# A four-layer attention kernel on one core: alternating the side layers, and taking scales and gate off TensorE

## The chip, the cores and the metric

One NeuronCore of a Trainium2 chip runs the whole program. The metric is device time in microseconds, median of several executions. The engines are TensorE (PE; its weight loads are PEld in the profile), VectorE (DVE), ScalarE (ACT), GpSimd (POOL) and SyncE (SP), which here only issues DMAs.

## The reference

Input x is [8, 512, 128] in float32. Four residual layers follow each other:

```
x = x + attn_a(layernorm(x))   # 16 heads of 8; per position a softmax over the 16 heads (h by t), not over positions
x = x + ffn(layernorm(x))      # 8 heads of 64, full softmax attention over the 512 positions,
                               # each head's output (plus bias bo) weighted by a gate: sigmoid(x @ Ws), top 3 of 8 kept
x = x + attn_b(layernorm(x))   # 16 heads of 8; causal linear attention over 8 buckets of 64 positions,
                               # q softmaxed over the 8 features, k = exp(k)
x = x + ffn(layernorm(x))      # same weights as above
```

So each of the 8 batch items passes through a, ffn, b, ffn. The ffn is by far the largest part and runs 16 times.

## The kernel before, in words

Everything is one hand-written program per engine, with semaphores between them. The ffn passes are numbered n = 0 to 15 ("periods"). A period has 32 units u: 8 heads by 4 tiles of 128 query rows. A unit is: two fp32r matmuls into one of three `scores` banks (`scores_step`, L1409), the row maximum on DVE (`max_step`), exp with row sum on ACT (`exp_step`), four 128x128 transposes on PE (`turn_step`), a copy back on ACT (`move_step`). Each engine's instruction stream is written out unit by unit, and everything else is put in at fixed slots of that stream (the tables from L244 on): an engine meets its slots strictly in this order.

What is placed in those slots:

- "misc" work, through one PSUM bank `misc`: the projections q, k (for a pair of heads) and v of the ffn as three fp32r matmuls of high and low parts (`split_product`), the transposed input `xt`, the gate's `logits`, the transposed gate `gate_t`, and `scale0` to `scale3`. The bank passes from task to task, so a task waits for the copy of the one before it.
- The probabilities are not normalised. After a pair of heads is through P*V (`pv_step`, into the one bank `heads_out`), `out_step` (L1016) multiplies by `scale_t` = gate times 1/row sum, laid out [128 (head, feature), 512 positions]. That tile is made by a reciprocal on DVE (`recip_step`), a product broadcast to 128x512 on POOL (`scale_step`, L620), four PE transposes (L1396) and an ACT copy (L733).
- `wo_step`: the output projection, fp32, started by gate times bias (`gate_t` by `bo`, L1452).
- One side layer at a time, a or b, of a later batch item. A side job begins in the second half of one period (its "head") and ends in the first half of the next (its "tail"). For layer a POOL makes eight 128x2048 products per item, which DVE reduces; layer b needs little of either.

The order of the side jobs is a0 to a7, then b0 to b7, and the ffn passes follow in the same order (job n is pass n). Periods 1 to 5 have a-work in tail and head, period 6 turns from a to b, periods 7 to 13 have b-work in both. Loops run over periods 1 to 5 and 7 to 13; periods 0, 6, 14, 15 are written out once. `x_all` holds 16 slots, so that b writes beside a.

SP places rows of q and k for the scores by SBUF-to-SBUF DMAs, eight a pair (`place_rows`, L514), and waits in its program order for each.

## Time and profile before

| | |
|---|---|
| median of 3 runs | 1212.51 us (1211.49 to 1212.54) |
| the profiled execution | 1212.49 us, of which the span of the instructions is 1210.7 us |
| TensorE | busy 1112.8 us, 92% of the span |
| VectorE | busy 856.8 us, 71% |
| ScalarE | busy 848.5 us, 70% |
| GpSimd | busy 445.4 us, 37% |
| DMA packets | 56597, 88.85 MB |

Busy time counts an instruction from its start to its end. Matmuls overlap: a single 128-column matmul is drawn 0.27 us long, but four in a row take 0.60 us, so each after the first takes 0.11 us. Lengths of rows "xN" are read in that way below. Periods begin in the trace at the copy of q1's high part (slot 0 on ACT): 206.8, 278.6, ... for a-periods, 706.0, 776.2, ... for b-periods.

### The profile page before, as it was taken

The page shows a single profiled execution, that of the slowest core. Times are in us where ns is not written, and L with a number is a line of the kernel's source. Part 1 is how long each engine was busy: PE and PEld are TensorE (multiplying, and loading weights), DVE is VectorE, ACT ScalarE, POOL GpSimd, SP SyncE. Part 2 cuts the span into 40 slices and gives each one's busy share as a digit, 9 for nine tenths or more (in the row PEclk, how much of TensorE's full clock was granted, in tenths as well). Part 3 has the DMA queues.
Part 4 walks back from the last instruction along what each step waited for, and adds up shares of the span by engine and source line. Part 5 has one row for each costly group of instructions (what it writes and reads, how often), then busy time and mean ns, then how long its engine had stood idle before and what let it go on. Part 6 is the DMA issues. An engine that isn't in the chain of part 4 may idle for free.

```text
span 1210.7 us, 21089 instructions
## 1 busy us (share of the span) xinstructions
PE 1112.8 (92%) x6568; PEld 783.7 (65%) x6568; DVE 856.8 (71%) x1663; ACT 848.5 (70%) x2002; POOL 445.4 (37%) x280
## 2 busy tenths in 40 slices
PE   3258999898999989899999999999999999999998
PEld 1145567575766757566776777677677767767675
DVE  7898886969779696986656666665666657565543
ACT  4056776767678677767868786886868688686774
POOL 7754955838386593840212112021211202121100
PEclk8579999999999999999999999999999999999999
DMA  4013232233233133233323332332343233234340
GB/s 122 0 44 82 49 88 69 62 87 80 57 80 84 46 87 87 52 79 87 74 58 87 87 72 58 95 82 56 87 95 81 51 93 87 54 85 96 88 96 10
DMA packets 56597, 88.85 MB, mean 73 GB/s; under 512 B 8552, under 2 KB 15216, under 8 KB 56560
## 3 DMA queue, kind: packets, MB, share of 16 engines
q1 hardware_dynamic: 56560, 88.38, 31.0%
q8 instruction: 20, 0.33, 0.1%
q14 instruction: 17, 0.14, 0.0%
HBM read 3.68 MB, written 2.10 MB: 5 GB/s over the span
## 4 chain that ended last, share of the span: by engine, by line
PE 70%; DVE 18%; issue 5%; ACT 4%; POOL 1%; DVEq 0%; DMA 0%; ACTq 0%; POOLq 0%
PE heads_out L1441 15%; PE turned L1426 14%; PE scores L1418 8%; PE scores L1419 7%; PE side L1454 4%; DVE neg_max L1008 4%; DVE a_s L1060 4%; PE misc L1369 3%; PE misc L1371 3%; PE misc L1370 3%; PE side L1477 3%; DVE s_o L1094 3%; ACT probs L764 2%; PE misc L1396 1%; PE side L1465 1%
## 5 line engine op out<-in xcount | busy, mean ns | idle before, releaser
L1008 DVE TENSOR_REDUCE neg_max<-scores 128x1 f32<-128x512 f32 x512 | 343.8, 680 | 139.3 <-PE scores L1419 139.2
L764 ACT ACTIVATE probs<-scores,neg_max 128x512 f32<-128x512 f32 x512 | 356.4, 696 | 69.5 <-DVE neg_max L1008 68.1
L770 ACT ACTIVATE probs_t<-turned 128x512 f32<-128x512 f32 x512 | 308.3, 602 | 93.3 <-PE turned L1426 90.9
L1426 PE MATMUL turned<-ident,probs 128*128 128x128 f32 x2048 | 312.6, 275 | 23.6 <-ACT probs L764 22.3
L1426 PEld LDWEIGHTS turned<-ident,probs 128*128 128x128 f32 x2048 | 247.9, 141 | 93.7 <-ACT probs L764 45.9
L624 POOL TENSOR_TENSOR scale_w<-gate,recip 128x512 f32<-128x512 f32 x63 | 65.9, 1046 | 543.5 <-DVE recip L1013 426.4
L1418 PE MATMUL scores<-k_lo,q_rows 128*128 128x512 f32 x512 | 259.1, 506 | 6.0 <-DVE k_lo L975 5.1
L1441 PE MATMUL heads_out<-probs_t,v_sb 128*64 128x512 f32 x1008 | 230.2, 598 | 0.0
L1419 PE MATMUL scores<-k_twice,q_rows 128*128 128x512 f32 x512 | 203.5, 398 | 0.0
L1441 PEld LDWEIGHTS heads_out<-probs_t,v_sb 128*64 128x64 f32 x1008 | 66.8, 136 | 117.8 <-issue 116.0
L1418 PEld LDWEIGHTS scores<-k_lo,q_rows 128*128 128x128 f32 x512 | 97.8, 191 | 68.5 <-issue 55.4
L490 POOL TENSOR_TENSOR a_prod<-a_p,s_qkv 128x2048 f32<-128x2048 f32 x27 | 125.7, 4671 | 15.8 <-DVE s_o L1094 14.6
L483 POOL TENSOR_TENSOR a_prod<-s_qkv 128x2048 f32<-128x2048 f32 x26 | 121.2, 4671 | 27.5 <-DVE a_s L1060 16.7
L764 ACT ACTIVATION_READ_ACCUMULATOR probs<-scores,neg_max 128x1 f32 x512 | 108.1, 211 | 0.0
L1419 PEld LDWEIGHTS scores<-k_twice,q_rows 128*128 128x128 f32 x512 | 98.7, 193 | 7.9
L1019 DVE TENSOR_TENSOR out_t<-heads_out,scale_t 128x512 f32<-128x512 f32 x63 | 43.0, 683 | 60.4 <-PE heads_out L1441 60.4
L1094 DVE TENSOR_REDUCE s_o<-a_prod 128x64 f32<-128x1024 f32 (+1 forms) x55 | 73.5, 1336 | 0.0
L1060 DVE TENSOR_REDUCE a_s<-a_prod 128x128 f32<-128x1024 f32 (+1 forms) x54 | 71.6, 1326 | 0.0
L738 ACT ACTIVATE q_hi<-misc 128x512 fp32r<-128x512 f32 x63 | 37.6, 596 | 40.0 <-PE misc L1371 40.0
L733 ACT ACTIVATE scale_t<-misc 128x512 f32<-128x512 f32 x64 | 37.9, 592 | 39.5 <-PE misc L1396 39.5
L975 DVE TENSOR_TENSOR q_lo<-misc,q_hi 128x512 fp32r<-128x512 f32 x63 | 43.4, 689 | 29.5 <-ACT q_hi L738 28.6
L1454 PE MATMUL side<-wo,out_t 128*128 128x128 f32 x480 | 63.4, 275 | 0.0
(194 smaller groups left out, 1524.7 us busy)
## 6 DMA issues: line engine op xcount, KB each, us to landing
q_rows<-q_hi SPq DMA_DIRECT2D x126, 256.0 KB, 3.7
k_twice<-k_hi SPq DMA_DIRECT2D x252, 128.0 KB, 2.8
q_rows<-q_lo SPq DMA_DIRECT2D x126, 128.0 KB, 3.7
out_dram<-x_all SPq DMA_DIRECT2D x7, 256.0 KB, 2.5
x_all<-in_L_attn_a_x_dram SPq DMA_DIRECT2D x2, 256.0 KB, 3.2
probs_t<-in_L_ffn_Wkv_dram SPq DMA_DIRECT2D x1, 512.0 KB
probs_t<-in_L_ffn_Wq_dram SPq DMA_DIRECT2D x1, 256.0 KB
wo<-in_L_ffn_Wo_dram SPq DMA_DIRECT2D x1, 256.0 KB
```

What stands on the lines that cost most here:

```text
L483: return engine.tensor_tensor(dst.rearrange("p (h t d) -> p h t d", h=AH, t=AH), q.to_broadcast([P, AH, AH, AD]), k.to_broadcast([P, AH, A ...
L490: return engine.tensor_tensor(dst.rearrange("p (h d t) -> p h d t", h=AH, d=AD), w.to_broadcast([P, AH, AD, AH]), v.to_broadcast([P, AH, A ...
L764: nc.scalar.activation(probs[:, u % 4, :], scores[u % 3][:, :], ACT.Exp, bias=neg_max[:, u:u + 1], accum_out=row_sum[:, u:u + 1]).then_inc ...
L770: nc.scalar.activation(probs_t[:, h % 4, :, t * P:(t + 1) * P], turned[u % 2][:, :].rearrange("p (c q) -> p c q", c=NT), ACT.Copy)\
L1008: nc.vector.tensor_reduce(neg_max[:, u:u + 1], scores[u % 3][:, :], AX.X, ALU.max, negate=True)\
L1060: ins = nc.vector.reduce_sum(a_s[:, t * AH:(t + 1) * AH, :][:, heads, :], src.rearrange("p (h t d) -> p h t d", h=AH, t=AH)[:, heads, :, : ...
L1094: ins = nc.vector.reduce_sum(s_o[:, t, :].rearrange("p (h d) -> p h d", h=AH)[:, heads, :], src.rearrange("p (h d t) -> p h d t", h=AH, d= ...
L1418: nc.tensor.matmul(dst, q_rows[:, p % 2, a, 1, q], k_lo[:, p % 2, :], start=True, stop=False)
L1419: nc.tensor.matmul(dst, q_rows[:, p % 2, a, 0, q], k_twice[:, p % 2, a, :], start=False, stop=True).then_inc(scores_ready, 1)
L1426: last = nc.tensor.transpose(tile_of(turned[u % 2], c), probs[:, u % 4, c * P:(c + 1) * P], ident[:, :])
L1441: last = nc.tensor.matmul(heads_out[a * FD:(a + 1) * FD, :], v_sb[:, c, h * FD:(h + 1) * FD], probs_t[:, h % 4, c, :], start=(c == 0), sto ...
L1454: last = nc.tensor.matmul(tile_of(side, t), out_t[:, p, t * P:(t + 1) * P], wo[:, p, :], start=False, stop=(p == NP - 1))
```

## The change

The loops are gone; all 16 periods are written out. The jobs come in a new order: a0 to a3, then b0, a4, b1, a5, b2, a6, b3, a7, then b4 to b7. Three slot tables replace the one, chosen by what a period carries: FIRST_PLACES (periods 0, 1, 3, 5, 7, 9), SECOND_PLACES (a-tail with b-head: 2, 4, 6, 8, 10), THIRD_PLACES (11 to 15). `x_all` is updated in place.

Scales: DVE forms the reciprocals, the product gate times reciprocal for only 8 values a row, and a transpose of a 128x128 tile in blocks of 32 by 32; SP sends the eight interesting rows of it to DRAM in two DMAs and reads them back in one, each row copied to 64 partitions. POOL's product, the PE transposes and the ACT copy go (kept for the very last pair alone). The gate takes the same way, DVE transpose and four DMAs, split into high and low parts of fp32r, so that gate times bias is one fp32r matmul with the bias in three parts. The logits take two matmuls a tile in place of three, and b's qkv projection becomes a split product of fp32r in place of one fp32 matmul. In layer a, POOL takes over the subtraction of the maximum and the normalising from DVE, and for two of the eight products it adds the two halves, so that DVE reduces half as much.

```
+        FIRST_PLACES = Places(
+            misc={0: "q1", 2: "k1", 5: "v0", 6: "v1", 7: "v2", 8: "v3", 9: "q2", 11: "k2", 16: "q3", 18: "k3", 21: "xt+", 22: "logits+", 23: "q0+", 25: "k0+"},
+            pv={4: "3-", 13: "0", 19: "1", 27: "2"}, scale={0: "3-", 11: "0", 17: "1", 23: "2"}, out={7: "3-", 17: "0", 20: "1", 31: "2"},
+            wo={14: (0, 1), 15: (2, 3)}, wo_add=15, gate=(5, 10), marks=10,
+            place_gate=19, norm=13, rstd=11, xn=17, store=13)
+        SECOND_PLACES = Places(
+            misc={0: "q1", 2: "k1", 5: "v0", 6: "v1", 7: "v2", 8: "v3", 9: "q2", 11: "k2", 14: "q3", 17: "k3", 19: "xt+", 22: "logits+", 25: "q0+", 26: "k0+"},
+            pv={3: "3-", 13: "0", 19: "1", 27: "2"}, scale={2: "3-", 14: "0", 16: "1", 25: "2"}, out={10: "3-", 18: "0", 24: "1", 29: "2"},
...
+        THIRD_PLACES = Places(
+            misc={0: "q1", 2: "k1", 4: "v0", 5: "v1", 8: "v2", 9: "v3", 10: "q2", 11: "k2", 15: "q3", 17: "k3", 20: "xt+", 23: "logits+", 24: "q0+", 26: "k0+"},
+            pv={2: "3-", 11: "0", 19: "1", 27: "2"}, scale={3: "3-", 12: "0", 20: "1", 23: "2"}, out={10: "3-", 16: "0", 23: "1", 28: "2"},
...
+        JOBS = [("a", m) for m in range(B // 2)]
+        for m in range(B - B // 2):
+            JOBS += [("b", m), ("a", m + B // 2)]
+        JOBS += [("b", m) for m in range(B - B // 2, B)]
...
+            def scale_out(n, p):
+                k = n * NP + p
+                sp.wait_ge(scale_turned_ready, k + 1)
+                if k >= 2:
+                    sp.wait_ge(scale_t_ready[p % 2], 16 * (k // 2))
+                for a in range(2):
+                    sp.dma_start(scale_rows[p % 2, a].rearrange("(i c) -> i c", i=QUADRANTS),
+                                 scale_turned[a:P:QUADRANT, p % 2, :]).then_inc(scale_rows_ready, 16)
+            def scale_in(n, p):
+                k = n * NP + p
+                sp.wait_ge(scale_rows_ready, 32 * (k + 1))
+                if k >= 2:
+                    sp.wait_ge(heads_scaled, k - 1)
+                src = scale_rows[p % 2]
+                sp.dma_start(scale_t[:, p % 2, :], bass.AP(src.tensor, src.offset, [[T, 2], [0, FD], [1, T]]))\
+                    .then_inc(scale_t_ready[p % 2], 16)
+            def place_gate(n):
+                sp.wait_ge(gate_turned_ready, n + 1)
+                sp.wait_ge(f_x_done, n)
+                for i in range(QUADRANTS):
+                    sp.dma_start(gate_t[0:3 * FH, :].bitcast(fp32)
+                                 .rearrange("p (t i q) -> p t i q", t=NT, i=QUADRANTS)[:, :, i, :],
+                                 gate_turned[i * QUADRANT:i * QUADRANT + 3 * FH, :]
+                                 .rearrange("p (t q) -> p t q", t=NT)).then_inc(gate_t_ready, 16)
...
+            def period(p):                                   # SP's order
+                for u in range(UNITS):
+                    if u - 1 in p.at.scale and runs(p.phase, p.at.scale[u - 1]):
+                        s, pair = seq_of(p.n, p.at.scale[u - 1])
+                        scale_out(s, int(pair))
+                    task = p.at.misc.get(u)
+                    if task and task[0] in "qk" and runs(p.phase, task):
+                        s, name = seq_of(p.n, task)
+                        if name[0] == "q":
+                            place_q(s, int(name[1]))
+                        else:
+                            place_k(s, int(name[1]))
+                    if u - 2 in p.at.scale and runs(p.phase, p.at.scale[u - 2]):
+                        s, pair = seq_of(p.n, p.at.scale[u - 2])
+                        scale_in(s, int(pair))
...
+            def a_subtract(m, g):                            # POOL, like a_normalise
...
+                at = halved_at(m, kind, t)                   # POOL: two of eight products are halved
...
+                nc.gpsimd.tensor_tensor(v[:, :, :, 0:n], v[:, :, :, 0:n], v[:, :, :, n:2 * n], ALU.add)\
+                    .then_inc(a_prod_ready, 1)
...
-            def recip_step(n, p):
+            def scale_step(n, p):                            # DVE
+                k = n * NP + p
                 dve.wait_ge(exp_done, n * UNITS + PAIR * (p + 1))
+                dve.wait_ge(gate_ready, n + 1)
...
                 nc.vector.reciprocal(recip[:, :, :], row_sum[:, PAIR * p:PAIR * (p + 1)]
                                      .rearrange("p (a t) -> p a t", a=2)).then_inc(recip_ready, 1)
+                dve.wait_ge(recip_ready, k + 1)
+                nc.vector.tensor_tensor(scale[:, :, 0:2], gate[:, :, 2 * p:2 * p + 2],
+                                        recip[:, :, :].rearrange("p a t -> p t a"), ALU.mult).then_inc(scale_ready, 1)
...
+                nc.vector.transpose(scale_turned[:, p % 2, :], scale[:, :, :].rearrange("p t c -> p (t c)")).then_inc(scale_turned_ready, 1)
...
+                    links.link(nc.vector.tensor_copy(gate_parts[:, :, 0:3:2, :], gate[:, :, :].rearrange(
+                        "p t (o h) -> p t o h", o=1).to_broadcast([P, NT, 2, FH])))
+                    links.link(nc.vector.tensor_tensor(gate_parts[:, :, 1, :], gate[:, :, :],
+                                                       gate_parts[:, :, 0, :].bitcast(fp32), ALU.subtract))
...
                     for t in range(NT):
-                        last = split_product(misc[:, t * FH:(t + 1) * FH], tile_of(xt_hi, t), tile_of(xt_lo, t),
-                                             ws_hi[:, :], ws_lo[:, :])
-                if name == "gate_t":
-                    pe.wait_ge(gate_ready, s + 1)
-                    for t in range(NT):
-                        last = nc.tensor.transpose(misc[0:FH, t * P:(t + 1) * P], gate[:, t, :], ident[:, :])
-                if name[:5] == "scale":
-                    pe.wait_ge(scale_ready, s * NP + (int(name[5]) + 1))
-                    for t in range(NT):
-                        last = nc.tensor.transpose(tile_of(misc, t),
-                                                   scale_w[:, t, :, :].rearrange("p a d -> p (a d)"), ident[:, :])
+                        dst = misc[:, 2 * t * FH:2 * (t + 1) * FH]
+                        nc.tensor.matmul(dst, tile_of(xt_hi, t), ws_both[:, :, :].rearrange("p k h -> p (k h)"),
+                                         start=True, stop=False)
+                        last = nc.tensor.matmul(dst[:, 0:FH], tile_of(xt_lo, t), ws_both[:, 0, :],
+                                                start=False, stop=True)
...
-                nc.tensor.matmul(tile_of(side, t), gate_t[:, t * P:(t + 1) * P], bo[:, :], start=True, stop=False)
+                nc.tensor.matmul(tile_of(side, t), gate_t[:, t * P:(t + 1) * P], bo_rows[:, :], start=True, stop=False)
...
+                if layer == "b":
...
+                    split_product(side[:, 0:3 * C], tile_of(b_xt_hi, t), tile_of(b_xt_lo, t), b_w_hi[:, :], b_w_lo[:, :])\
+                        .then_inc(side_full, 1)
+                    return
```

## Rows read from the trace of the kernel before

**Rows 1.** Busy time of each engine by period (start:end; us busy, count), clock, DMA share, GB/s
```profile
206.80:278.60 71.80, 67.24 (x394) 46.42 (x393) 59.59 (x108) 52.03 (x123) 45.55 (x18) 1.00 0.31 73
494.00:565.50 71.50, 67.03 (x395) 46.45 (x393) 56.57 (x105) 51.84 (x124) 35.57 (x16) 1.00 0.32 74
706.00:776.20 70.20, 69.78 (x428) 50.07 (x427) 44.43 (x101) 52.94 (x126) 11.53 (x16) 1.00 0.33 78
```

**Rows 2.** The page's chain of work that ended last: shares by engine
```profile
PE 70%; DVE 18%; issue 5%; ACT 4%; POOL 1%; DVEq 0%; DMA 0%; ACTq 0%; POOLq 0%
```

**Rows 3.** Timeline of PE: start, us, line, tile, count
```profile
745.42 0.60 PE L1396 MATMUL misc<-ident,scale_w 128*128 128x128 f32 x4
746.29 0.39 PE L1452 MATMUL side<-bo,gate_t 128*128 128x128 f32 x2
760.24 0.81 PE L1477 MATMUL side<-b_w,s_xt 128*128 128x384 f32 x2
761.46 0.60 PE L1392 MATMUL misc<-ident,gate 128*8 128x128 f32 x4
772.49 0.25 PE L1371 MATMUL misc<-ws_hi,xt_hi 128*128 128x8 f32 x1
772.60 0.25 PE L1369 MATMUL misc<-ws_lo,xt_hi 128*128 128x8 f32 x1
...
755.01 0.40 PE L1370 MATMUL misc<-xt_hi,w_lo 128*128 128x512 f32 x1
755.25 0.39 PE L1371 MATMUL misc<-xt_hi,w_hi 128*128 128x512 f32 x1
```

**Rows 4.** Groups of PE by line: count, busy, mean ns of one, idle before
```profile
L1396 PE MATMUL misc<-ident,scale_w 128*128 128x128 f32 x256 | 38.3, 272 | 0.1
L1477 PE MATMUL side<-b_w,s_xt 128*128 128x384 f32 x64 | 26.0, 488 | 0.0
```

**Rows 5.** Groups of ACT, DVE and POOL, the same columns
```profile
L733 ACT ACTIVATE scale_t<-misc 128x512 f32<-128x512 f32 x64 | 37.9, 592 | 39.5 <-PE misc L1396 39.5
L1060 DVE TENSOR_REDUCE a_s<-a_prod 128x128 f32<-128x1024 f32 (+1 forms) x54 | 71.6, 1326 | 0.0
L931 DVE BATCH_NORM_STATS2 f_stats<-x_all 128x6 f32 (+1 forms) x68 | 14.7, 279 | 0.1
L1013 DVE RECIPROCAL recip<-row_sum 128x8 f32<-128x8 f32 x64 | 12.5, 196 | 13.1 <-ACT probs L764 12.0 <-issue 1.1
L1074 DVE TENSOR_TENSOR a_s<-a_s,a_max 128x512 f32<-128x512 f32 x12 | 10.2, 847 | 0.4
L1107 DVE TENSOR_TENSOR s_o<-s_o,a_rec 128x512 f32<-128x512 f32 x6 | 4.1, 681 | 0.0
L991 DVE SCALAR_TENSOR_TENSOR gate<-g_rank,g_sig 128x32 f32<-128x32 f32 x16 | 3.2, 203 | 0.6
L624 POOL TENSOR_TENSOR scale_w<-gate,recip 128x512 f32<-128x512 f32 x63 | 65.9, 1046 | 543.5 <-DVE recip L1013 426.4
L483 POOL TENSOR_TENSOR a_prod<-s_qkv 128x2048 f32<-128x2048 f32 x26 | 121.2, 4671 | 27.5 <-DVE a_s L1060 16.7
```

**Rows 6.** Waits inside one b-period (776 to 846 us): total, times, longest
```profile
DVE neg_max L1008 <- PE scores L1419: 11.9, 13, 2.4
DVE out_t L1019 <- PE heads_out L1441: 3.8, 1, 3.8
ACT probs L764 <- DVE neg_max L1008: 2.0, 4, 0.6
```

**Rows 7.** DMA issues by line: KB each, median us from issue to landing
```profile
q_rows<-q_hi SPq DMA_DIRECT2D x126, 256.0 KB, 3.7
out_dram<-x_all SPq DMA_DIRECT2D x2, 128.0 KB, 1.9
```

**Rows 8.** SP's own time at its issues of a k placement (timeline)
```profile
760.63 0.46 SPq L530 DMA_DIRECT2D k_twice<-k_hi  x1
761.13 0.60 SPq L531 DMA_DIRECT2D k_twice<-k_hi  x1
```

More of the change, by code:

```diff
@@ L273, in bass_hybrid_attention_ffn_kernel @@
-        G_SIDE_RSTD, G_SCORES, G_VALUES = 12, (18, 22, 22, 23), (24, 29, 34, 34)
-        G_REST_VALUES = (32, 36, 36, 39)
-        G_MASKS = (34, 34, 35, 37, 39, 39, 39)
+        @dataclass
+        class Places:
+            misc: dict
+            pv: dict
+            scale: dict
+            out: dict
+            wo: dict
+            wo_add: int
+            gate: tuple
+            marks: int
+            place_gate: int
+            norm: int
+            rstd: int
+            xn: int
+            store: int
@@ L546, in _ @@
+            for p in ALL_PERIODS:
+                period(p)
             for g, (first, cols) in enumerate(HALVES):
@@ L833, in period @@
                 for u in range(UNITS):
+                    if u == G_SPLIT - 1 and p.phase == "first":
+                        nc.scalar.activation(bo_hi[0:FH, :], raw_bo[0:FH, :], ACT.Copy).then_inc(bo_split, 1)
                     side_slot(p, "tail", p.tail, p.tail_m, u - 1 + UNITS)
@@ L870, in _ @@
             side_ot("start", 0)
-            for task in ORDER["start"]:
+            for task in START_MISC:
                 misc_step("start", -1, task)
@@ L1598, in tail @@
                     last_wo(g, (NP - 2,))
-                misc_step("tail", PERIODS, "scale3-")
+                misc_claim(PERIODS, "scale3-")
+                pe.wait_ge(last_scale_ready, 1)
+                for t in range(NT):
+                    last = nc.tensor.transpose(tile_of(misc, t), last_scale[:, t, :, :].rearrange("p a d -> p (a d)"),
+                                               ident[:, :])
+                last.then_inc(misc_full, 1)
                 last_heads(1)
```

564 lines of the change are left out of this document (304 added, 260 removed).

## The prediction, made before the changed kernel was timed

> **What bounds the kernel now.** I read the periods first, then the chain, then the groups. By period [rows 1] TensorE is the limit: in a b-period it is busy 69.78 of 70.20 us, in an a-period 67.24 of 71.80 us, at a clock of 1.00 in both, which is its full 2.4 GHz level. So a b-period has 0.4 us without PE and an a-period 4.6 us. DVE (59.6 us of 71.8) and POOL (45.6 us) are well loaded in a-periods and idle a lot in b-periods (44.4 and 11.5 of 70.2 us). The chain of work that ended last agrees: 70% of it is PE, 18% DVE, 4% ACT [rows 2]. DVE's waits in a b-period are for PE: 11.9 us for scores and 3.8 us at `out_t`, where P*V stands just ahead, while ACT waits for DVE only 2.0 us [rows 6]. What is taken off PE therefore shortens a period nearly one to one, until another engine or a latency takes over; and an a-period can give back up to 4.2 us more. One unit is 70.2 / 32 = 2.2 us.
>
> **The change part by part: PE.** Four 128-column transposes take 0.60 us and one is drawn 0.27, so each adds 0.11 [rows 3, 4].
> - Scales: 63 of the 64 groups of four go: 252 x 0.11 = 27.7 us, by the finer (0.60 - 0.272) / 3 = 0.109, 27.5 us.
> - Gate transposes: 16 groups of four [rows 3]: 64 x 0.109 = 7.0 us.
> - Gate by bias: an fp32 matmul is two rows, 0.39 us for two, so 0.112 each, 0.224 a tile [rows 3]. The fp32r form with few columns starts one every 0.11 us (772.49 to 772.60), and 512 columns every 0.24 (755.01 to 755.25). For 128 columns I take 0.112: the rows of 8 columns already take that, so it is the weight load and not the columns. Saving 0.112 x 64 tiles = 7.2 us. Bounds: nothing saved if it took 0.224, 7.2 at best.
> - Logits: 12 matmuls of 0.11 a period become 8: 4 x 0.112 x 16 = 7.2 us.
> - b's qkv: 0.81 us for the two rows of one tile, one being 0.488 long, so each adds 0.323 and a tile takes 0.647 [rows 3, 4]. Three fp32r passes of 384 columns: 512 columns take 0.24; less 128 columns at 1/2.4 ns each gives 0.187, three are 0.56. Saving 0.087 x 32 tiles = 2.8 us. Bounds 0 and 8 us.
>
> Together 51.7 us, 3.1 us in every period and up to 0.35 more in one with b.
>
> **The other engines** [rows 5]. ACT loses four copies of 0.592 us and the gate's, about 3 us a period: it had 52.9 of 70.2 and stays off the path. DVE gains a period: four products (8 values; nearest row 0.203) and four transposes of 128 columns (not in the trace; nearest the 128-column statistics, 0.279; bounds 0.2, and 0.68 as for 512 columns), which is 4 x 0.48 = 1.9 us, and 0.9 us for the gate (product, copy, subtraction, transpose). Layer b adds one 512-column subtraction, 0.69. Layer a loses 2 x 0.85, 0.68, and half of four reductions of 1.33, together 5.0 us. DVE in a mixed period: (59.6 + 44.4) / 2 + 2.8 - 2.5 + 0.3 = 52.6 us; in a b-period 47.9 us. Neither reaches 65. POOL in a mixed period: half of 45.6 + 11.5, less 4 x 1.046, plus about half of 7.5 us for an a-job (three products of 512 at 1.05, two adds of 1024 at an estimated 2.2, between 1.046 and 4.671): 28 us. Off the path. The added copies and clears at the start are two ACT/DVE instructions of 0.3 to 0.5 us each: I take +0.5 us.
>
> **Loops written out.** The program is fetched once instead of looped. Period 6 (494.0 to 565.5) is such a stretch already and takes 71.5 us beside 71.8 in the loop [rows 1]: cost 0.
>
> **Alternation.** Nine periods (2 to 10) now carry one a-half and one b-half. PE work there is (67.24 + 69.78) / 2 = 68.5 less 3.3. Time without PE before, over those nine: five a-like at 4.6 and four b-periods at 0.4, 24.6 us. After: between 0.4 and 4.6 each; DVE at 52.6 of 67 us is as tight as in an a-period (83%) or a little less, so I take the middle, 2.5, in sum 22.5: a gain of 2 us. Periods 11 to 13 have less PE to hide behind: 1.0 in place of 0.4, +1.8 us.
>
> **The new path of a scale.** DVE reciprocal, product, transpose 0.7 us; two issues at 0.46 to 0.6 [rows 8] and a landing in DRAM like the 128 KB store, 1.9 us; then 256 KB back, landing after about 3.7 us like the 256 KB placement of q [rows 7]: 6.9 us. Slots between `scale` and `out` are 3 at least (FIRST pair 1, THIRD pair 1), which is 3 x 2.2, and `out_step` stands behind a maximum of 0.7: 7.3 us. That just fits. But SP keeps one order. In FIRST, `scale_in` of pair 1 stands behind `place_k` of k3, which waits for ACT and issues four times 0.6 us: about 2 us late. In SECOND, pair 0 stands behind q3's placement (late 1.4 us) and pair 2 behind q0 and k0 of the next pass (late 2.1 us). Behind a late `out_step` on DVE are the row maxima, then exp, then the transposes. The cover is what DVE already bears without PE stopping: 3.8 us at `out_t` in a period with 0.4 us idle [rows 1, 6]. The bounds are 0 and, if nothing covers it, 6 x 2.0 + 5 x 3.5 = 30 us. I take 4, near the covered end, because the 3.8 us row is at this very instruction.
>
> **Sum**, against the profiled 1212.49 us (its span 1210.7; the median of the runs is 1212.51, the same): -51.7 - 2 + 1.8 + 4 + 0.5 = -47.4, giving 1165.
>
> **A transfer on few DMA engines.** In a b-period 16 DMA engines are busy 0.33 of the time and move 78 GB/s [rows 1], so a busy one moves 78 / (16 x 0.33) = 14.8 GB/s. The 256 KB placement of q takes 3.7 us over 16 of them, 1.1 us of it transfer at that rate, 2.6 fixed. `scale_in` reads from an access pattern whose outermost dimension is 2 (two heads), then 64 copies, then the row. If it were served by two engines, each would move 128 KB in 8.9 us, and it would land after 11.5 us.
>
> The Trainium skill, "DMA: Bandwidth & Descriptors", section "Rules for kernel authors", says that an outermost dimension of fewer than 16 confines a DMA to that many engines. No row here shows a transfer of that kind, so by rows alone it is open; by the rule `scale_in` uses two, and the sum would be that of rival 1.
>
> **Rivals.**
> 1. *Two engines for `scale_in` (slower).* The chain is 0.7 + 0.6 + 1.9 + 11.5 = 14.7 us, against 3 slots (7.3 with the offset), 4 (9.5), 5 (11.7), 6 (13.9): late 7.4, 5.2, 3.0, 0.8 before SP's order adds its 2 to 3.5. Beyond the 3.8 us of cover each time, a FIRST period (leads 7, 6, 3, 8) loses 3.6 + 2 = 5.6 us, a SECOND (8, 4, 8, 4) 2 x 1.4 + 3.5 = 6.3, a THIRD (7, 4, 3, 5) 1.4 + 3.6 = 5.0: 6 x 5.6 + 5 x 6.3 + 5 x 5.0 = 90 us, giving 1165 - 4 + 90 = 1251. Those two engines would also be busy 4 x 8.9 = 36 us a period beside their 0.33 x 70 = 23, so q and k placements behind them come late too; that could reach 1300. It decides from a landing of about 8 us on. For it: the shape of the pattern. Against: the leads of three slots.
> 2. *SP's order is not covered.* The 30 us above in place of 4: 1191. For it: DVE at 80% has less room to catch up than in a b-period. Against: the 3.8 us borne now.
> 3. *Alternation pays in full.* All nine mixed periods come to 0.4 us without PE and nothing is late: 19 + 4 us less, 1142. For it: DVE and POOL loads are evened out. Against: the a-half still makes PE wait on DVE.
> 4. *No change* would need a loss of exactly the size of the gain, a point between 1 and 2.
>
> **Chances.** Forecast 1165: 0.52, its own range 1148 to 1182. Rival 3: 0.10. Rival 2: 0.14. Rival 1: 0.22; other 0.02. The bounds of the unknown costs (7.2 and 2.8 us on PE, 5 us idle) lie inside the forecast's range. The range from 1141 to 1250 takes in rivals 2 and 3 and nearly half of 1, and leaves under 2 in 10. Change under 0.2% is about what a measurement here cannot tell. Faster 0.75: forecast, rivals 2, 3 less a tail of 2; slower 0.22; same 0.03.
>
> **What would show it.** A period of 67 to 67.7 us with PE busy over 64; no rows for `scale_w`; `scale_t` from DRAM landing after 3 to 4 us (rival 1: over 8, with `out_t` waiting on DMA and PE's transposes waiting on ACT); `out_t` waits on DMA of 0 to 3 us in FIRST and SECOND periods (rival 2: PE idle beside them); b's qkv at 0.56 us a tile. Wrong if DVE transposes cost far over 0.3 us, or if gate DMAs (24 rows of short pieces) delay the placements behind them; these I took as nothing, since they are four issues of 0.6 us in a gap of SP before q0.

## The result, and the profile after

The changed kernel takes 1318.75 us, median of 4 runs (1316.88 to 1325.17), against 1212.33 us (1211.49 to 1212.54) before: a ratio of 1.089, 95% interval 1.085 to 1.093. The forecast was 1165 and its range ended at 1250, so direction and range are both wrong.

Two things went wrong, and they partly hide one another (the experiments price them at 94.5 and 52 us alone, 125 together). The transfer that brings the scales back lands after 7.4 us and not 3.7 (a landing is the time from the issue to the last raise of the transfer's semaphore), and short VectorE instructions stand still while POOL forms a product; below this is called a hold. From the page of the changed kernel: its busy line, the granted clock of TensorE in 40 slices, and the chain by engine and by line. The last row is the clock's line of the kernel before:

```profile
PE 1116.4 (85%) x6156; PEld 771.0 (58%) x6156; DVE 939.9 (71%) x1845; ACT 819.6 (62%) x1925; POOL 422.9 (32%) x249
PEclk8579998899988999899998999998999999989899
PE 37%; DVE 20%; DMA 15%; ACT 11%; SPq 7%; POOL 7%; issue 3%; DVEq 0%; POOLq 0%
DMA scale_t<-scale_rows 12%; PE heads_out L1586 9%; PE turned L1571 7%; PE scores L1563 4%; ACT probs L895 4%; DVE neg_max L1148 4%; PE scores L1564 4%; POOL a_prod L539 3%; POOL a_prod L546 3%; PE misc L1520 2%; DVE s_o L1251 2%; PE misc L
```

```profile
PEclk8579999999999999999999999999999999999999
```

PE's share of the chain falls from 70% [rows 2] to 37%. DMA, which had no share before, has 15%, and one transfer, `scale_t` from `scale_rows`, is 12% of the whole span.

Periods of the changed kernel, one of each kind, in the form of [rows 1]. Here and below a period runs from the first exp of a pass to that of the next. The first line is a SECOND period (a-tail, b-head), the second a FIRST (b-tail, a-head), the third a THIRD (b and b):

```profile
394.20:476.60 82.40, 69.03 (x380) 47.53 (x378) 58.62 (x112) 51.58 (x122) 20.30 (x10) 0.94 0.32 78
476.60:555.50 78.90, 71.25 (x388) 49.11 (x388) 57.29 (x120) 50.01 (x118) 35.49 (x21) 0.94 0.34 85
1026.90:1098.10 71.20, 66.99 (x402) 48.20 (x401) 47.63 (x114) 50.48 (x121) 7.41 (x12) 0.98 0.37 91
```

Before, a period of the loops took 70.2 to 71.8 us at a clock of 1.00. The nine mixed periods (2 to 10) now take 78 to 82 us, together some 85 us more than before, and are where most of the 106 us went. PE stands still for 13.4 and 7.7 us in the two shown, and their mean granted clock is 0.94: in stretches behind a stall it is the lower of its two levels, 1.2 GHz, and the matmuls themselves take longer. The same kind of scores matmul at either level, from the chain, and the window of the second (its clock of 0.50 stands ahead of the last two numbers); PE had stood still for 3.8 us just ahead of it:

```profile
426.00 0.24 PE scores L1564
478.56 0.43 PE scores L1564
478.00:481.00 3.00, 3.00 (x11) 2.38 (x11) 2.70 (x8) 3.00 (x8) 0.80 (x2) 0.50 0.22 48
```

In all, the clock is at the lower level for 164 us of the changed kernel and for 60 us of the kernel before.

The waits of VectorE and ScalarE (total, times, longest), then the chain of a SECOND period in order of time, and ahead of it the instruction that made the tile to be sent:

```profile
DVE out_t L1173 <- DMA scale_t<-scale_rows: 82.7, 26, 6.1
ACT probs L895 <- DVE neg_max L1148: 212.8, 158, 6.1
```

```profile
432.56 0.31 DVE L1168 STREAM_TRANSPOSE scale_turned<-scale 128x128 f32<-128x128 f32 x1
433.18 0.62 SPq L577
433.85 0.62 SPq L577
434.51 0.70 SPq L582
435.26 1.07 SPq L582
436.44 0.53 SPq L599
437.01 2.03 DMA scale_rows<-scale_turned
439.06 7.98 DMA scale_t<-scale_rows
447.13 0.70 DVE out_t L1173
447.88 3.65 PE heads_out L1586 x16
```

This is read downwards. The tile is ready at 432.9, but SP first issues the placement of q (four issues, L577 and L582) and then the scales' own (L599) at 436.4; the eight rows reach DRAM in 2.0 us; they come back after 8.0; `out_t` frees `heads_out`, and PE can go on. Over all 63 transfers the semaphore records give a landing of 7.0 to 9.6 us, median 7.45. They also show why: the semaphore of `scale_t` is raised three times a transfer (96 for 32), once 1.0 us after the issue and twice at the end, while a placement of q or k raises its own 16 times (4096 for 256). The DMA packets say the same. A stretch in which this transfer runs nearly alone has a DMA share of 0.13, two of sixteen engines, and moves 50 GB/s (the last two numbers):

```profile
406.80:412.00 5.20, 4.00 (x15) 2.65 (x15) 5.17 (x4) 2.31 (x6) 4.55 (x1) 0.76 0.13 50
```

So two engines share the work: 128 packets of 2 KB, 84 ns each (median), two at a time. The Trainium skill, "DMA: Bandwidth & Descriptors", section "Rules for kernel authors", has just this (an outermost dimension under 16 confines a DMA to at most as many engines), and the trace agrees.

The two engines are then late for others too. The placement of k for the next pass is issued behind a `scale_t`; in the THIRD period shown above it lands after 6.35 us (median of all 252 such issues 2.9), and PE waits 3.6 us for it, most of the 4.1 us by which that period is longer than in e1 below:

```profile
1089.62 6.35 DMA k_twice<-k_hi
```

The second cause is seen only when two engines' timelines are laid beside one another. POOL, then DVE:

```profile
407.26 4.55 POOL L546 TENSOR_TENSOR a_prod<-a_p,s_qkv 128x2048 f32<-128x2048 f32 x1 [2.44 <-DVE s_o L1251]
```

```profile
407.10 0.68 DVE L1148 TENSOR_REDUCE neg_max<-scores 128x1 f32<-128x512 f32 x1
407.69 4.16 DVE L1111 TENSOR_TENSOR g_den<-g_exp 128x32 f32<-128x32 f32 x1
411.89 0.18 DVE L1112 TENSOR_SCALAR g_den<-g_den 128x32 f32<-128x32 f32 x1
```

A product of 32 elements takes 4.16 us and ends 0.04 us after POOL's product does; usually it takes 0.18. In the groups of DVE (count, busy, mean ns) three kinds suffer so:

```profile
L1074 DVE TENSOR_SCALAR f_xn<-x_all,f_mv,f_rstd 128x128 f32<-128x128 f32 x68 | 48.6, 780 | 1.3 <-POOL f_rstd L721 1.2
L1163 DVE TENSOR_TENSOR scale<-gate,recip 128x8 f32<-128x8 f32 x63 | 27.2, 432 | 2.2
L1111 DVE TENSOR_TENSOR g_den<-g_exp 128x32 f32<-128x32 f32 x16 | 26.0, 1627 | 0.0
L1168 DVE STREAM_TRANSPOSE scale_turned<-scale 128x128 f32<-128x128 f32 x63 | 19.7, 312 | 2.2
```

Their medians are 0.34, 0.17 and 0.18 us; what they take beyond that is 30, 16 and 23 us, 69 in all (9 before, for the first and last). Each of the 21 instructions of these kinds (with the second `g_den`, L1112) that took over 0.5 us ends 0.02 to 0.09 us after a POOL product does. In the kernel before, the first operation on `g_den` already took 489 ns in the mean, and 172 in the median:

```profile
L982 DVE TENSOR_SCALAR g_den<-g_exp 128x32 f32<-128x32 f32 x16 | 7.8, 489 | 0.0
```

`f_xn` had no such neighbour in the loops before: there the first scores product stood in POOL's slot 18, after it, and the new tables put it in slot 15, ahead of `f_xn` in 17. `scale` is new on DVE, and `g_den` was one float32 operation with a constant and is now a product of two tensors. Row maxima and the sums over POOL's products, with one SBUF input or none, run beside POOL unhindered. The Trainium skill, "SBUF — State Buffer", section "Summary: rules for kernel authors", states the rule: where a DVE instruction has two SBUF inputs and the GpSimd one reads SBUF, or the DVE one is in a two-port mode, the second to issue fully blocks until the first finishes. The rows above agree; in e3 below one instruction waited on past the end of the first, and there the measurement decides.

### The profile page after: what moved, and what is told of

The parts are those of the page before. It is cut to its first block, busy times and chain, and to the rows that moved or that the text cites. A ratio compares the mean times of both kernels' runs of the same rounds, so it can differ in the third digit from the quotient of the medians.

```text
span 1318.9 us, 17918 instructions
## 1 busy us (share of the span) xinstructions
PE 1116.4 (85%) x6156; PEld 771.0 (58%) x6156; DVE 939.9 (71%) x1845; ACT 819.6 (62%) x1925; POOL 422.9 (32%) x249
## 4 chain that ended last, share of the span: by engine, by line
PE 37%; DVE 20%; DMA 15%; ACT 11%; SPq 7%; POOL 7%; issue 3%; DVEq 0%; POOLq 0%
DMA scale_t<-scale_rows 12%; PE heads_out L1586 9%; PE turned L1571 7%; PE scores L1563 4%; ACT probs L895 4%; DVE neg_max L1148 4%; PE scores L1564 4%; POOL a_prod L539 3%; POOL a_prod L546 3%; PE misc L1520 2%; DVE s_o L1251 2%; PE misc L1522 2%; PE misc L1521 2%; ACT probs_t L901 2%; DVE g_den L1111 2%
## 5 line engine op out<-in xcount | busy, mean ns | idle before, releaser
L1571 PE MATMUL turned<-ident,probs 128*128 128x128 f32 x2048 | 325.3, 283 | 51.7 <-ACT probs L895 51.0
L1571 PEld LDWEIGHTS turned<-ident,probs 128*128 128x128 f32 x2048 | 258.3, 145 | 140.9 <-ACT probs L895 83.4
L1564 PE MATMUL scores<-k_twice,q_rows 128*128 128x512 f32 x512 | 209.8, 410 | 0.0
L782 POOL TENSOR_TENSOR b_ctx<-a_prod,ctx_mask 128x144 f32<-128x144 f32 x56 | 26.2, 491 | 388.7 <-DVE a_prod L1301 332.6
L1586 PEld LDWEIGHTS heads_out<-probs_t,v_sb 128*64 128x64 f32 x1008 | 67.3, 138 | 132.1 <-issue 120.0
L1563 PEld LDWEIGHTS scores<-k_lo,q_rows 128*128 128x128 f32 x512 | 101.6, 198 | 73.2 <-issue 65.5
L1564 PEld LDWEIGHTS scores<-k_twice,q_rows 128*128 128x128 f32 x512 | 102.4, 200 | 3.7 <-issue 1.5
L721 POOL TENSOR_TENSOR f_rstd<-f_var,minus_half 128x4 f32<-128x4 f32 x16 | 16.3, 1017 | 182.2 <-DVE f_var L1070 182.2
L1251 DVE TENSOR_REDUCE s_o<-a_prod 128x64 f32<-128x1024 f32 (+2 forms) x55 | 66.3, 1223 | 6.6 <-POOL a_prod L546 6.6
L1520 PE MATMUL misc<-xt_lo,w_hi 128*128 128x512 f32 x126 | 55.2, 438 | 11.8 <-DVE q_lo L1104 11.0
L1214 DVE TENSOR_REDUCE a_s<-a_prod 128x128 f32<-128x1024 f32 (+2 forms) x54 | 64.3, 1209 | 0.0
```

The costliest lines, as they stand in the source:

```text
L1214: ins = nc.vector.reduce_sum(a_s[:, t * AH:(t + 1) * AH, :][:, heads, :], src[:, heads, :, 0:upto], AX.X)
L1251: ins = nc.vector.reduce_sum(s_o[:, t, :].rearrange("p (h d) -> p h d", h=AH)[:, heads, :], src[:, heads, :, 0:upto], AX.X)
L1520: nc.tensor.matmul(dst, l_hi, r_lo, start=True, stop=False)
L1563: nc.tensor.matmul(dst, q_rows[:, p % 2, a, 1, q], k_lo[:, p % 2, :], start=True, stop=False)
L1564: nc.tensor.matmul(dst, q_rows[:, p % 2, a, 0, q], k_twice[:, p % 2, a, :], start=False, stop=True).then_inc(scores_ready, 1)
L1571: last = nc.tensor.transpose(tile_of(turned[u % 2], c), probs[:, u % 4, c * P:(c + 1) * P], ident[:, :])
```

## Experiments

All run three rounds beside the kernel before, whose medians were 1212.3 to 1212.7 us.

| run | edit | median us (range) | ratio to before, 95% |
|---|---|---|---|
| e1 | `scale_t` over 16 engines | 1245.5 (1240.9 to 1246.2) | 1.0265 [1.0242, 1.0288] |
| e2 | POOL's products in quarters | 1311.6 (1306.6 to 1323.9) | 1.0807 [1.0781, 1.0832] |
| e3 | e1 and e2 | 1219.7 (1214.6 to 1234.8) | 1.0062 [1.0038, 1.0086] |
| e4 | old order of jobs | 1299.1 (1294.8 to 1300.1; one more took 5953.2) | 1.0695 [1.0674, 1.0717] |
| e5 | kernel before, short logits | 1210.3 (1209.7 to 1211.0) | 0.9984 [0.9975, 0.9994] |
| e6 | e1, and nothing held | 1193.5 (1192.8 to 1196.0) | 0.9849 [0.9832, 0.9865] |
| e7 | e6, old order of jobs | 1196.3 (1195.4 to 1198.3) | 0.9866 [0.9849, 0.9882] |
| e8 | e6 with the slow `scale_t` | 1288.0 (1284.7 to 1289.6) | 1.0624 [1.0601, 1.0647] |
| e9 | e6, one POOL wait dropped | 1218.8 (1217.7 to 1221.4) | 1.0061 [1.0044, 1.0077] |
| e10 | e6, one product a job out | 1183.2 (1181.8 to 1184.0) | 0.9762 [0.9746, 0.9778] |
| e11 | e6, `scale` as it was | 1208.9 (1207.4 to 1211.2) | 0.9969 [0.9959, 0.9978] |
| e12 | e6, no halving in values | 1195.2 (1194.2 to 1196.7) | 0.9859 [0.9842, 0.9875] |
| e13 | two products a job out | 1180.8 (1180.5 to 1181.4) | 0.9740 [0.9724, 0.9757] |
| e14 | e6, small sums on DVE | 1176.7 (1175.9 to 1177.0) | 0.9705 [0.9689, 0.9721] |
| e15 | e13 and e14 | 1163.1 (1162.6 to 1163.3) | 0.9591 [0.9575, 0.9607] |

**e1: sixteen engines.**

```diff
-                sp.dma_start(scale_t[:, p % 2, :], bass.AP(src.tensor, src.offset, [[T, 2], [0, FD], [1, T]]))\
-                    .then_inc(scale_t_ready[p % 2], 16)
+                for a in range(2):
+                    sp.dma_start(scale_t[a * FD:(a + 1) * FD, p % 2, :],
+                                 bass.AP(src.tensor, src.offset + a * T, [[0, FD], [1, T]]))\
+                        .then_inc(scale_t_ready[p % 2], 16)
```

> Edit: the transfer that spreads the scale rows over the 128 partitions (scale_t from scale_rows) is issued as two transfers of 64 partitions each, so that each can be spread over sixteen DMA engines; the waits count two. Nothing else changes. Theory A (the landing of scale_t, median 7.4 us in the changed kernel, is what costs): landing falls to 3 to 4 us, the 82.7 us that VectorE waits for scale_t nearly vanish, the mixed periods fall from 80 to 75 us or less, total 1250 to 1285. Theory B (VectorE instructions are held behind a running POOL product, scale_t is hidden by the rest): landing falls all the same, total 1300 to 1319. Theory C (the alternation itself overloads VectorE and TensorE in the mixed periods): within 1305 to 1319.

It gave 73 us back, somewhat more than theory A said. The landing (page, KB each and median us), DVE's wait, and a SECOND, a FIRST and a THIRD period:

```profile
scale_t<-scale_rows SPq DMA_DIRECT2D x126, 128.0 KB, 2.9
```

```profile
DVE out_t L1175 <- DMA scale_t<-scale_rows: 10.5, 6, 2.1
```

```profile
680.40:756.60 76.20, 66.50 (x374) 46.42 (x374) 58.63 (x112) 51.58 (x122) 20.31 (x10) 0.96 0.35 84
756.60:830.70 74.10, 68.92 (x395) 46.33 (x393) 58.94 (x120) 49.45 (x117) 35.37 (x21) 1.00 0.37 90
973.40:1040.50 67.10, 66.45 (x404) 47.76 (x403) 47.65 (x114) 50.34 (x121) 7.42 (x12) 1.00 0.41 96
```

The semaphore is now raised 16 times a transfer. The THIRD period, in which POOL forms no products, is 67.1 us, 3.1 below [rows 1]: there the change now pays what TensorE was forecast to save. The mixed ones are still 2 to 6 us longer than before, with DVE as busy as in the changed kernel: the holds are untouched (80 us in all here; `scale` alone went from 16 to 27, as it now meets products in the FIRST periods too). PE's wait for placements of k falls from 9.1 to 0.3 us.

**e2 and e3: POOL's products in quarters.** A first try at the holds.

```diff
+                for i in range(PIECES):          # PIECES = 4
+                    h = slice(i * n, (i + 1) * n)
+                    last = nc.gpsimd.tensor_tensor(d[:, h], q[:, h].to_broadcast([P, n, AH, AD]),
+                                                   k.to_broadcast([P, n, AH, AD]), ALU.mult)
```

> Edit: every attention product that POOL forms (4.1 to 4.6 us, 2048 to 4096 elements a partition in one instruction) is issued as four instructions over four heads each; the last one signals. Nothing else changes. Theory B (short VectorE instructions with two SBUF inputs, and the float32 normalisation, are held until a running POOL instruction ends: 64.6 us beyond their usual duration in f_xn, g_den and scale): the longest of them falls from 4.2 to 4.7 us to 1.2 us or so, their excess to a quarter, total 1270 to 1295. Theory A (scale_t's landing is the bound): the excess falls, but total stays at 1305 to 1322, also because four instructions of POOL cost some 0.1 us more each. If VectorE is held across the four pieces the durations stay at 4 us and the time too.

> Edit: both of the edits before, scale_t in two transfers and POOL's products in quarters. If A and B are the causes and no third one is as large, the mixed periods come to 72 us or less and the total to 1200 to 1240, and the mean granted clock rises from 0.94 towards 0.97. If they hide one another, the sum is more than the two apart. Theory C (the alternation, its load and its order of work cost what is left): total stays above 1270.

e2 gained only 7 us, with ranges that overlap and inside what theory A said, so by itself it decides little: `f_xn` fell to at most 1.4 us, but not `scale`. From e3, DVE and then POOL (five quarters in one row):

```profile
676.98 3.98 DVE L1191 TENSOR_TENSOR scale<-gate,recip 128x8 f32<-128x8 f32 x1
680.99 0.31 DVE L1196 STREAM_TRANSPOSE scale_turned<-scale 128x128 f32<-128x128 f32 x1
```

```profile
674.72 6.21 POOL L767 TENSOR_TENSOR a_prod<-a_p,s_qkv 128x512 f32<-128x512 f32 x5
```

VectorE did not get in between the quarters; it waited for the end of the row. In the gate step it did get in, but once per quarter, so that five instructions that need 1.6 us took about 5. Cutting POOL's work up is half a cure: e3 is 26 us below e1. Both edits together give 99 us, more than 73 and 7. The total lies in the expected 1200 to 1240, but the mixed periods do not come to 72 us or less: in the profiled execution, the longest of e3 with a span of 1233.1 us, they take 73 to 78.

**e4: the order alone.**

```diff
-        JOBS = [("a", m) for m in range(B // 2)]
-        for m in range(B - B // 2):
-            JOBS += [("b", m), ("a", m + B // 2)]
-        JOBS += [("b", m) for m in range(B - B // 2, B)]
+        JOBS = [("a", m) for m in range(B)] + [("b", m) for m in range(B)]
```

> Edit: the changed kernel with the passes in the order of the kernel before (eight of the first layer, then eight of the second); scale and gate path, fewer small passes and the slots of each kind of period stay. Theory C (the alternation is the cause): about 1165 to 1215. Theories A and B (the slow landing and the held VectorE instructions sit in every period beside a first-layer job, alternated or not): seven periods at 80.3 and eight at 71.3 instead of eleven and four, so 1319 - 4 x 9 = 1283, range 1270 to 1300.

1299, just inside the 1270 to 1300 of theories A and B and far above theory C: the order accounts for 20 of the 106 us. With the order of before, a period between two a-jobs takes 79.6 to 81.1 us (DVE 64.1 to 64.7) and one between two b-jobs 71.3 to 75.2, against 71.8 and 70.2.

**e5: one part alone, on the kernel before.**

```diff
-                        last = split_product(misc[:, t * FH:(t + 1) * FH], tile_of(xt_hi, t), tile_of(xt_lo, t),
-                                             ws_hi[:, :], ws_lo[:, :])
+                        nc.tensor.matmul(dst, tile_of(xt_hi, t), ws_both[:, :, :].rearrange("p k h -> p (k h)"),
+                                         start=True, stop=False)
+                        last = nc.tensor.matmul(dst[:, 0:FH], tile_of(xt_lo, t), ws_both[:, 0, :],
+                                                start=False, stop=True)
```

> Edit: the kernel before with one part of the change alone: the logits of the gate as two matmuls a tile (both parts of the weights beside one another, then the low part of the input), the exponentials of both sums, and their product on VectorE. Everything else is the kernel before. The prediction's term for this part was 7.2 us of TensorE over 16 passes. If it lies on the path: 1203 to 1207. If TensorE's saving is taken up by waits elsewhere (the product on VectorE, with two SBUF inputs, held behind a POOL product in the first-layer passes): 1208 to 1214.

2 us of the 7.2. An a-period and a b-period of it:

```profile
365.90:437.90 72.00, 67.03 (x389) 45.97 (x389) 60.20 (x109) 52.06 (x124) 45.51 (x18) 1.00 0.31 73
788.40:858.10 69.70, 69.28 (x424) 49.60 (x423) 44.56 (x103) 52.74 (x127) 11.52 (x16) 1.00 0.34 79
```

The b-period gives 0.5 (priced 0.45); the a-period [rows 1], in which DVE is busy 60 us, gives nothing and loses 0.2. A new hold is not the reason: the product takes 0.60 us in such a period, where the sum at this place took 0.57 before. But the part also adds 0.6 us of work to DVE. So the saving on TensorE was paid out only in the periods in which TensorE is the limit.

**e6: nothing held.** Beside e1's edit, gate x reciprocal becomes a reduction over one tile with both factors side by side, and POOL's two products at the critical places wait.

```diff
-                nc.vector.tensor_tensor(scale[:, :, 0:2], gate[:, :, 2 * p:2 * p + 2],
-                                        recip[:, :, :].rearrange("p a t -> p t a"), ALU.mult).then_inc(scale_ready, 1)
+                nc.vector.tensor_reduce(scale[:, :, 0:2], both, AX.X, ALU.mult).then_inc(scale_ready, 1)
...
+                if t == 0 and n is not None and n < LAST:          # a_scores_step
+                    pool.wait_ge(f_xn_ready, n + 2)
...
+                if t == NT - 1 and n is not None:                  # a_values_step
+                    pool.wait_ge(g_compared, n + 1)
```

> Edit: scale_t in two transfers, as in the first run; the product gate x reciprocal formed by a reduction over one tile that holds both factors side by side (one SBUF input instead of two); and POOL starts its first scores product only after f_xn, and its last values product only after the gate's comparisons, so that the VectorE instructions with two SBUF inputs or the float32 normalisation do not meet a running product. POOL's products are whole again. Theory B (the holds cost what is left in the mixed periods): excess of f_xn, g_den and scale falls from 80 us to under 10, mixed periods from 75 to 72 us, total 1200 to 1220. If the delay of the POOL products costs as much as the holds: 1235 to 1250. If a reduction is held too, scale keeps its 3.2 us.

1193.5: 1.5% faster than the kernel before, and below the 1200 to 1220 that theory B said. What is left of the holds is 6 us, all of it ahead of period 1. The same 8 values a row, DVE and POOL:

```profile
649.09 0.17 DVE L1170 TENSOR_REDUCE scale<-gate_recip 128x8 f32<-128x16 f32 x1
649.29 0.31 DVE L1174 STREAM_TRANSPOSE scale_turned<-scale 128x128 f32<-128x128 f32 x1
```

```profile
643.11 9.10 POOL L546 TENSOR_TENSOR a_prod<-a_p,s_qkv 128x2048 f32<-128x2048 f32 x2
```

While the second of two products runs, the one-input form takes 0.17 us, where the two-input form at this place took 3.2. A FIRST, a SECOND and a THIRD period, then PE's busy line and DVE's wait:

```profile
572.30:644.00 71.70, 67.97 (x396) 46.55 (x394) 53.21 (x120) 49.38 (x117) 35.40 (x21) 1.00 0.38 93
644.00:713.60 69.60, 64.51 (x377) 44.67 (x376) 51.53 (x113) 51.21 (x121) 20.41 (x10) 1.00 0.39 92
921.30:988.40 67.10, 66.45 (x404) 47.76 (x403) 47.57 (x114) 50.33 (x121) 7.42 (x12) 1.00 0.39 96
```

```profile
PE 1070.8 (90%) x6156; PEld 739.1 (62%) x6156; DVE 873.4 (73%) x1845; ACT 812.9 (68%) x1925; POOL 423.2 (36%) x249
```

```profile
DVE out_t L1179 <- DMA scale_t<-scale_rows: 10.4, 6, 1.9
```

PE has the same 6156 matmuls as in the changed kernel and is busy 46 us less. That difference goes with the granted clock, whose mean is 0.938 there and 0.976 here, as in the kernel before; 60 us are at the lower level here, 164 there.

**e7 and e8: the order and the landing, on e6.** e7 is e6 with e4's order; e8 is e6 with the one slow transfer.

> Edit: as the run before, with the passes in the order of the kernel before (eight of the first layer, then eight of the second). Theory C2 (a first-layer job costs 4 to 9 us a period more than a second-layer job wherever it stands): eight periods of 72 to 74 and eight of 67, which is 10 to 25 us below the run before, 1180 to 1205. If the alternation pays now that the two stalls are gone (VectorE's load spread evenly, as the change means it): above the run before by 5 to 15 us.

> Edit: the run e6 with scale_t in one transfer again (landing 7.4 us), so it is the changed kernel without the holds alone. Theory: landing and holds lie on the same chain (VectorE late makes scale_out late, scale_in late, out_t late, and VectorE waits): 1285 to 1305, and VectorE still waits 70 to 90 us for scale_t. If the holds were the larger cause: 1250 to 1270.

e7 is 2.8 us above e6, and their ranges overlap by 0.6 us: once nothing is late, the alternation is worth about what was forecast, or nothing. Neither of the two cases expected came out: 1196.3 lies inside 1180 to 1205, but that case meant 10 to 25 us below e6, and the other 5 to 15 above. The old order's a-periods take 74.7 us in the slots made for a mixed one, its b-periods 67.1, so a pair is 141.8 against e6's 141.3. e8 has the holds gone and the landing slow: 1288. With e1 and e6 this makes a square: the slow landing costs 73 us beside the holds and 94.5 without them; the holds cost 31 us beside the slow landing and 52 without it. Removed alone they give 73 + 31 = 104 us, together 125; their costs alone, 94.5 and 52, add up to 146. So part of each is hidden while the other is there. Expected of e8 was 1285 to 1305.

**e9, e11 and e12: which hold costs what.** e9 drops the `g_compared` wait of e6, e11 restores the two-input `scale`, e12 sets `TREE_VALUES = ()`, so that POOL no longer halves one product a job.

> Edit: the run e6 without one of its two POOL waits: the last values product no longer waits for the gate's comparisons, so it starts some 2 us earlier and the first of the gate's VectorE instructions meets it. If the hold of VectorE (4.0 us on g_den, five to seven times) costs more than the later product: 1200 to 1212. If the later product costs as much (POOL's chain bounds the mixed periods): 1188 to 1196.

> Edit: the run e6 with gate x reciprocal as a product of two SBUF tensors again, the two POOL waits kept: what the hold of this one instruction costs. In the first run it lasted 2.0 us in the one kind of period and 3.15 in the other, 27 us in all beyond its 0.17. If each hold lies on the path: 1213 to 1222. If half of it is covered by VectorE's idle time: 1200 to 1210. If none: 1194.

> Edit: the run e6 without POOL's halving of the third values product (2.35 us less of POOL a job, one sum of VectorE twice as long, about 1.2 us more). If POOL's chain bounds the mixed periods: 1178 to 1190. If VectorE does: 1196 to 1206.

The hold of `g_den` costs 25.2 us net of the later product (27 us more held time than in e6), that of `scale` 15.4 (16 us held): nearly one to one in both cases. e9 is above both of its cases. e11's 1208.9 falls in the range written for half, because that range counted on the 27 us held in e1, and here only 16 were. Of the 52 us of all holds 11 remain, as a difference and not by a run of its own, for `f_xn` (26 us more held in e1 than in e6) and the further 11 us of `scale` in e1; in sum 75 us less held time gave 52. e12 is 1.7 us above e6, between its two cases, and the ranges overlap: the SECOND period stays at 69.4 us with POOL at 18.0 in place of 20.4 us and VectorE at 52.6 in place of 51.5. A lighter POOL seems to be paid for by a heavier VectorE.

**e10, e13 to e15: what holds e6 above the forecast.** These leave work out from the third first-layer job on, so their results are not those of the reference: e10 the last values product of each job, e13 also the last scores product, e14 fifteen sixteenths of VectorE's sums, e15 what e13 and e14 leave out together.

```diff
+                if m >= A_AHEAD:                                   # e14, both sums
+                    heads = slice(heads.start, heads.start + 1)
...
+                if m >= A_AHEAD and t == NT - 1:                   # e10; e13 the same for the scores
+                    dst = prod_of(m, 1, t)[:, 0:AH]
```

> Edit: the run e6 with POOL's fourth values product of each first-layer job left out from the third job on (a product of 16 elements stands for it, 4.6 us less of POOL a job; VectorE's sums stay), so part of the first layer's result is not computed. If POOL's chain of eight products from slot 19 to slot 8 bounds the mixed periods (69.4 and 71.7 us): both fall towards 68 and the total to 1165 to 1180. If VectorE's load or TensorE is the bound there: 1188 to 1196.

> Edit: the run e10 (last values product of each first-layer job left out) with the last scores product left out too, from the third job on; part of the first layer's result is not computed. POOL loses 9.2 us a job. The question is what holds the other kind of mixed period at 71.7 us, which none of the runs e6, e9, e10, e11 and e12 moved. If POOL's chain of scores products does: it falls to 68 or 69 and the total to 1165 to 1172. If VectorE or TensorE's own work does: it stays at 71.7 and the total at 1181 to 1185.

> Edit: the run e6 with VectorE's sums over POOL's products cut to one head in sixteen from the third job on (ten instructions of about 1.2 us a job become some 0.1 to 0.2), so most of the first layer's result is not computed; POOL's products stay whole. If VectorE's load is what holds the mixed periods (51.5 and 53.2 us busy): both fall to 67 to 69, total 1150 to 1170. If POOL's chain holds them: 1180 to 1192.

> Edit: the two runs before together: two products of POOL a job and most of VectorE's sums left out. It shows what TensorE's own work leaves: if nothing but TensorE bounds the mixed periods then, they come to 67 to 68 us as the second-layer ones, and the total to 1150 to 1165, which is the forecast's 1165. If they stay above 70, the missing part of the forecast is in TensorE's passes or its order.

A FIRST and a SECOND period of e13, e14 and e15:

```profile
563.70:635.20 71.50, 67.67 (x392) 46.08 (x391) 53.26 (x120) 49.28 (x118) 31.16 (x21) 1.00 0.38 94
635.20:702.70 67.50, 64.38 (x377) 44.54 (x376) 51.35 (x112) 51.21 (x121) 16.01 (x10) 1.00 0.40 95
```

```profile
560.50:630.90 70.40, 67.69 (x394) 46.49 (x393) 45.95 (x120) 48.91 (x117) 34.42 (x20) 1.00 0.38 95
630.90:698.70 67.80, 64.15 (x375) 44.39 (x375) 46.49 (x112) 51.16 (x121) 21.30 (x11) 1.00 0.39 95
```

```profile
551.50:620.50 69.00, 66.02 (x386) 45.15 (x386) 46.00 (x120) 48.87 (x118) 31.38 (x21) 1.00 0.40 97
620.50:688.00 67.50, 65.37 (x384) 46.07 (x383) 46.22 (x112) 51.00 (x123) 15.69 (x10) 1.00 0.40 95
```

The SECOND period comes from 69.6 to 67.5 us when POOL's last values product is out, and to 67.8 when DVE's sums are small: either is enough. The FIRST hardly moves for POOL alone (71.7 to 71.5), gives 1.3 us for DVE alone and 2.7 for both: there products and sums, which follow one another, hold it together. e15 takes 1163.1 us. That is near the forecast of 1165, but with work left out that the kernel must do. So the forecast is about what the kernel takes with most of that work out of TensorE's way. Of the four, only e15 fell in a range written ahead (1150 to 1165), and even there the FIRST period is 69.0 us and not 67 to 68; e10 and e14 lie between their cases, e13 just below its second.

## Why the prediction was wrong, step by step

- **The new path of a scale, +4 us: failed.** This is the largest miss. It priced the way back like a placement of q, 3.7 us; the landing is 7.45. Nor did the cover of 3.8 us at `out_t` exist in the mixed periods: there PE waits up to 2.1 us for `out_t` itself, and up to 3.9 us for exp behind the chain from a late `out_t`. The row was misread. VectorE stood those 3.8 us because PE was still at P*V, 834.62 to 838.27 in the rows below this list, and `out_t` came right behind it; a late scale begins to cost only after that. The term measures 73 us with the holds and 94.5 without them (e1, e8 against e6).
- **Rival 1: its mechanism is the one that came, chance 0.22.** Its cost, 86 us, is near those 73 and 94.5, but by two errors that cancel: it priced the landing at 11.5 us, from 14.8 GB/s an engine, and let it decide only from 8. By its packets an engine moves 2 KB in 84 ns, 24 GB/s; and at 7.45 us it already cost that much. Its second effect was there too: PE waited 9.1 us in all for placements of k, in three THIRD periods, and 0.3 in e1.
- **The other engines: the durations were right, their neighbours were not looked at.** The product is 0.17 us (priced 0.203), the transpose 0.31 (0.279). DVE at 52.6 us in a mixed period: e6 has 53.2 and 51.5. POOL at 28: 35.4 and 20.4, mean 27.9. But in the changed kernel DVE is busy 57 to 59 us, because `scale`, `g_den` and `f_xn` are held under POOL's products. No step asked what runs on POOL at those slots. That is worth 31 us in the changed kernel, 52 when nothing else is late. The rows that warned were there: `g_den` (the row L982 above) and one `f_xn`, 4.41 us, already went far over their usual time before.
- **"Neither reaches 65 ... off the path": failed.** With both causes gone e6 is still 28 us above the forecast, and e15 puts 30 us on POOL's products and DVE's sums. An engine at 52 or 28 of 70 us is not a bound by its load, but by its chain.
- **PE, -51.7 us: right in size where TensorE is the limit, paid only in part.** b-periods fall from 70.2 to 67.1, the 3.1 forecast (e1, e6). A b tile of qkv takes 0.54 us against the 0.56 priced. But a pair of mixed periods in e6 is 141.3 us against 142.0 before, though PE is busy 132.5 us in it against 137.0: the saving turned into waits. e5 shows the same with one part: 0.5 us in a b-period, none in an a-period.
- **Alternation, -2 us: right where nothing is late** (-2.8, e7 to e6, ranges just overlapping), and wrong in the kernel as it is (+20, e4): eleven periods now have an a-half and take 78 us or more, where in the old order there are seven. Its assumed 2.5 us without PE are 3.7 and 5.1 even in e6.
- **Start and loops, +0.5 and 0: right.** The first exp begins at 69.3 us, 69.2 before; the THIRD periods of e6 with b on both sides take 66.6 to 67.3.
- **Rival 2, 1191, not shown.** e6 comes near that number, but its waits at `out_t` are 10.4 us in all, so not by SP's order. SP's order is a part of what makes the scales late in the changed kernel (in the chain above, 3.6 of the 14.3 us from the finished tile to `out_t`).
- **The gate's DMAs, taken as nothing: right.** In the list of waits of the changed kernel none is for `gate_t`.
- **Not in the sum at all: the clock.** 46 us more of PE's busy time in the changed kernel than in e6 go with a lower granted clock behind its stalls. The clock came back when only the landing and the holds were mended, so it is their effect and not a third cause. Why the two causes together cost less than their sum was not tested apart.

The rows of the kernel before behind the 3.8 us of cover, PE and then VectorE:

```profile
834.62 3.65 PE L1441 MATMUL heads_out<-probs_t,v_sb 128*64 128x512 f32 x16
838.32 0.69 DVE L1019 TENSOR_TENSOR out_t<-heads_out,scale_t 128x512 f32<-128x512 f32 x1 [3.77 <-PE heads_out L1441]
```

## What to carry to other kernels

When small work is moved from POOL or TensorE to VectorE, look up for each of its slots what POOL runs there: an instruction of 8 values with two SBUF inputs can cost most of the length of POOL's (3.2 us here), and the same arithmetic as a one-input reduction 0.17. A wait that an engine bears now is room for a late transfer only if the engine that matters has no work of its own in it today. Count the engines of a new DMA by its outermost dimension before its bytes are priced, and ask what is issued behind it. A saving on the bounding engine is worth its sum only in periods in which the others are not chained to it; ask for each period kind apart.

## What the runs showed that was not expected

- Two DMA engines move 256 KB in 7.45 us (median of 63), sixteen land the same bytes in two halves, each after 2.9. The price of few engines is a factor of 2 to 3 here, not 8.
- A held VectorE instruction is not let in at every end of a POOL instruction. In e3 `scale` waited 3.98 us, across three ends of quarters of 1.25 us; in the gate step of the same kernel four of five DVE instructions got in at the next end, and the one-input reciprocal was not held. Why the one and not the other stays open.
- VectorE's transpose of 128x128 (0.31 us) and a one-input reduction (0.17) run beside a POOL product without delay; the float32 subtraction and multiplication with per-row scalars (`f_xn`) does not: up to 4.67 us for 0.34.
